# The last image's experts on all its tokens, with matrices in dead buffers, and the end of the run placed by a table of its own

## The chip, the cores and the metric

One core of one Trainium2 chip runs the kernel; the other cores are idle. The metric is device time of one execution in microseconds (us), as a median of runs. A core has five engines with queues of their own: PE (TensorE, matrix products), DVE (VectorE), ACT (ScalarE), POOL (GpSimd) and SP (SyncE, here used for transfers alone). Matrix products write to PSUM; everything else lies in SBUF or in DRAM.

## What is computed

Eight images of 128 channels and 32×32 pixels go through six residual layers: a deformable convolution, self-attention over pixels, then, with the 1024 pixels as tokens of 128 numbers, attention with a distance bias, a mixture of experts, linear attention (called layer3 below) and a second mixture of experts. The change is about the two mixtures, which are alike:

```
t = t + _L2_ffn_ref(_ln_t(t), gate_w, gate_b, W1, b1, W2, b2)

logits = xf @ gate_w + gate_b                      # 8 experts
probs = jax.nn.softmax(logits, axis=-1)
top2_vals, top2_idx = jax.lax.top_k(probs, 2)
cw = zeros((N, Ee)).at[arange(N)[:, None], top2_idx].add(top2_vals)
def step(acc, params):
    w1, bb1, w2, bb2, we = params
    h = jax.nn.gelu(xf @ w1 + bb1, approximate=False)
    y = h @ w2 + bb2
    return (acc + we[:, None] * y, None)
```

A token's weight `cw` is zero for all but two of the eight experts. An expert is a 128→256→128 network with biases, in float32.

## The kernel before

**Stages of an image.** The front is group norm, deformable convolution, both attentions; it fills the hooks G (0 to 52, beside the convolution) and X (0 to 77, beside the attentions). What comes after the attentions is cut into small steps, by threads: `gating` (layer norm, logits, softmax, ranks, then the two steps COUNT and ROUTE that give every token-expert pair its place), `send`, `experts`, `fetch`, `settle`, each for the first (l = 0, "a") and the second FFN (l = 1, "b"), and `layer3` with 34 steps between them. `rear` is the second FFN's fetch and settle and then the final transposes and the store of the image.

**Sorted blocks.** Of 1024 tokens with two experts each come 2048 pairs. POOL writes the normalised tokens into DRAM in the order of their experts (`send`, L664: sixteen indirect DMAs into `xs`). 23 blocks of 128 pairs (`NBLK`, with room for blocks that aren't full) are then worked off: SP fetches the blocks (`blocks_sb<-xs`, L575) and for every block its expert's matrices, 321 KB, into one of six slots of `wring` (`weights`, L556 and L557; the expert's number is read from `owner`). PE transposes the blocks (L967), multiplies (L981), ACT applies Gelu (L1251), PE multiplies again (L993), DVE adds the bias into `by` (L1611), SP stores `by` to `ys` (L586). POOL gathers the results by pair into `gotten` (`fetch`, L676: again sixteen indirect DMAs), and DVE adds them to the tokens with their probabilities (`settle` and `rear`, L1632 and L1643). For the settle of the second FFN the tokens lie in `tokC`, one tile for all images.

**Order.** The engines' programs are unrolled and every engine works in order, so the order written is the order run. `periods` (L466) lays periods p = 0 to 10 one after the other. In period p the front is that of image p; beside it run, at hooks given by lists (`GATE_A_AT`, `EXPERTS_A_AT` and so on, turned into places by `placed`), the first FFN of image p−1, layer3 and the second FFN of image p−2 and the rear of image p−3 (`g_sides`, `x_sides`). The last three periods have no front; the same lists run there with nothing between the steps, so image 7 passes its stages after image 6, period by period.

**PSUM.** Four half-banks of 128×512 floats (`RING`: pt, pv, 3a, 3b) are shared by all threads; `shared_banks` deals them out ahead, the least recently used first. PE waits for a bank in `claim` until its reader has called `released`.

**Waits around the change.** DVE's step 33 of layer3 (L1797) writes `tokC` and so waits for the final transposes (`final_T`) of the image before. `fetch` waits on POOL for all stores to `ys`; `first_blocks` on SP waits for `owned` and, ahead of the blocks, for all sixteen sends. In the last periods nothing is beside image 7's second FFN.

Of the kernel before, what the change touches and what calls it, by code (L numbers as in the profile page):

```python
# [20 lines left out]
P = 128  # L21
B = 8
# [23 lines left out]
MULTIPLY_AT = [-1, 0, 1, 1, 3, 3, 3, 6, 7, 7, 9, 10, 10, 11, 11, 13, 14, 15]  # L46
# [23 lines left out]
RINGW, STORES = 6, 3  # L70

# [15 lines left out]
EARLY_GATING, EARLY_LAYER3, LATE_GATING = 4, 3, 11  # L87
# [8 lines left out]
REAR_AT = [2, 2, 6, 8, 17, 19, 20, 20, 24, 24, 24, 25, 25, 25, 27, 27, 32, 32]  # L96
REAR_PLACES = placed(0, REAR_AT, G_HOOKS)
LAYER3_AT = [0, 0, 3, 3, 7, 7, 7, 8, 8, 12, 12, 12, 12, 12, 15, 15, 19, 20, 22, 23, 24, 25, 26, 28, 29, 29, 30, 30, 30, 31, 31]
LAYER3_PLACES = placed(EARLY_LAYER3, LAYER3_AT, G_HOOKS)
GATE_A_AT = [1, 4, 4, 4, 7, 7, 7, 9, 14, 17, 17, 20, 20, 22]  # L100
# [3 lines left out]
GATE_B_AT = [37, 40, 42, 44, 44, 46, 46, 46, 46, 52, 52]  # L104
GATE_B_PLACES = placed(0, GATE_B_AT, G_HOOKS)
LATE_GATE_AT = [0, 4, 8, 10, 12, 12, 14]
LATE_GATE_PLACES = placed(LATE_GATING, LATE_GATE_AT, X_HOOKS)
SEND_B_AT = [19, 19, 25, 25, 25, 27, 27, 27]
SEND_B_PLACES = placed(0, SEND_B_AT, X_HOOKS)
EXPERTS_A_AT = [1, 1, 3, 3, 3, 6, 8, 9, 10, 11, 13, 13, 15, 16, 17, 18, 19, 21, 22, 23, 24, 25, 26, 28, 29, 29, 29, 29]  # L110
EXPERTS_A_PLACES = placed(0, EXPERTS_A_AT, X_HOOKS)
FETCH_A_AT = [38, 38, 38, 40, 40, 43, 49, 58]
FETCH_A_PLACES = placed(0, FETCH_A_AT, X_HOOKS)
SETTLE_A_AT = [54, 54, 56, 56, 59, 59, 59, 66]
SETTLE_A_PLACES = placed(0, SETTLE_A_AT, X_HOOKS)
EXPERTS_B_AT = [41, 41, 41, 41, 42, 42, 43, 44, 45, 47, 48, 49, 53, 53, 54, 54, 55, 59, 60, 60, 61, 66, 71, 71, 71, 71, 71, 71]
EXPERTS_B_PLACES = placed(0, EXPERTS_B_AT, X_HOOKS)
EARLY_GATE_AT = [68, 68, 75, 76]
EARLY_GATE_PLACES = placed(0, EARLY_GATE_AT, X_HOOKS)
EARLY_LAYER3_AT = [71, 74, 77]  # L120
EARLY_LAYER3_PLACES = placed(0, EARLY_LAYER3_AT, X_HOOKS)
START_AT = [17, 22, 22, 32, 33, 36, 39, 39, 39, 44, 47, 49, 50, 51, 54, 55, 56, 58, 59, 59, 62, 63, 66, 66, 66, 68, 71, 72, 73, 73, 74]
START_PLACES = placed(0, START_AT, X_HOOKS)
FIRST_A = 1
FIRST_B = 28


def claims(thread, l, step):
# [14 lines left out]
    elif thread == "experts":  # L143
# [6 lines left out]
        if step == 0:  # L150
            yield "blocks", l, 0
    elif thread == "rear":
# [13 lines left out]
def shared_banks():  # L166
# [3 lines left out]
    def take(ring, keys):  # L170
        for key in keys:
            bank = min(ring, key=lambda b: used.get(b, -1))
            banks[key] = bank
            used[bank] = len(banks)

    for n in range(G_HOOKS):
        for thread, l, places in (("rear", 0, REAR_PLACES), ("layer3", 0, LAYER3_PLACES), ("gating", 1, GATE_B_PLACES),
                                  ("gating", 0, GATE_A_PLACES)):
            for step in places[n]:
                take(RING, claims(thread, l, step))  # L180
# [1755 lines left out]
```

## Time and profile before

| | us |
|---|---|
| median of 3 runs | 2657.48 (2654.15 to 2661.48) |
| profiled run, its own time | 2672.42 |
| its span in the trace | 2670.6 |
| PE busy | 1907.0 (71%) |
| DVE busy | 1487.5 (56%) |
| ACT busy | 1020.9 (38%) |
| POOL busy | 614.2 (23%) |

Shares are means over the whole span. The steady part, in which fronts and backs of several images overlap, and the end, in which fronts have run out, have different limits; the views by slice and by stretch keep them apart. Matmuls of float32 stand in the trace as two instructions each, so "x4" of 128x512 are two matmuls. In a row of a timeline the bracket gives the idle time ahead of it on that engine and what ended it.

### The profile page before, as it was taken

The numbers are of one execution on the slowest core, as the hardware profiler recorded it, in microseconds if no ns is written. First come the engines' busy times: TensorE is split into PE (matmuls) and PEld (weight loads), VectorE is DVE, ScalarE is ACT, GpSimd is POOL, SyncE is SP. The second block draws the span as 40 slices with busy tenths as digits, with TensorE's granted clock in tenths as the row PEclk, the third lists the DMA queues.
The fourth block names the chain that finished last, engine by engine and source line by source line (L and its number), as shares of the span: only waits on it lengthen the run. The fifth ranks groups of instructions, "written<-read, shape, count | busy, mean of one in ns | idle before, by whom it ended". The sixth has DMA issues, their size and how long they took to land.

```text
span 2670.6 us, 35713 instructions
## 1 busy us (share of the span) xinstructions
PE 1907.0 (71%) x10720; PEld 1511.4 (57%) x10720; DVE 1487.5 (56%) x3415; ACT 1020.9 (38%) x1800; POOL 614.2 (23%) x599
## 2 busy tenths in 40 slices
PE   3678777867788777877788777877788778544523
PEld 1555665656566655656566655656566666443422
DVE  2356556775467645775478645775478635731521
ACT  2034164426362436415362536415362534221211
POOL 0000202032203122332204122332204122432322
PEclk7989989988898889988899889988899889777757
DMA  7801951573457444673458444673449444155233
GB/s 242 183 1 52 214 145 58 133 181 111 122 144 176 137 137 134 151 192 99 126 143 196 133 132 134 155 187 102 123 141 199 123 132 112 35 162 144 74 103 104
DMA packets 278313, 358.64 MB, mean 134 GB/s; under 512 B 31328, under 2 KB 205376, under 8 KB 277824
## 3 DMA queue, kind: packets, MB, share of 16 engines
q1 hardware_dynamic: 260000, 314.63, 44.8%
q0 software_dynamic: 16384, 33.59, 4.5%
q10 hardware_dynamic: 1696, 7.66, 0.7%
q8 instruction: 103, 1.69, 0.3%
q14 instruction: 130, 1.06, 0.1%
HBM read 283.57 MB, written 72.19 MB: 133 GB/s over the span
## 4 chain that ended last, share of the span: by engine, by line
PE 30%; DVE 20%; ACT 10%; issue 10%; another core or an unknown queue 7%; DVEq 6%; DMA 5%; SPq 4%; ACTq 3%; POOL 3%; PEld 1%; PEldq 0%; POOLq 0%
PE pair L933 6%; PE pair L981 3%; PE pair L801 3%; PE pair L993 2%; PE pair L814 2%; ACT L1251 2%; ACT hidden_sb L1251 2%; PE pair L775 2%; DMA prob<-hats 2%; POOL gotten L676 2%; SPq L486 2%; PE pair L941 2%; DVE dist L1445 2%; PE pair L727 2%
## 5 line engine op out<-in xcount | busy, mean ns | idle before, releaser
L814 PE MATMUL pair<-dist,thirds 128*128 128x256 f32 (+6 forms) x1440 | 306.4, 364 | 83.3 <-DVE dist L1445 70.0
L1251 ACT ACTIVATE hidden_sb<-pair,wring 128x128 f32<-128x128 f32 x736 | 211.3, 368 | 385.5 <-PE pair L981 244.7
L814 PEld LDWEIGHTS pair<-dist,thirds 128*128 128x128 f32 x1440 | 262.0, 208 | 138.1 <-DVE dist L1445 77.4
L981 PE MATMUL pair<-turned_sb,wring 128*128 128x128 f32 x1472 | 238.1, 308 | 124.9 <-DVEq L1599 58.1
L981 PEld LDWEIGHTS pair<-turned_sb,wring 128*128 128x128 f32 x1472 | 208.9, 214 | 175.8 <-DVEq L1599 84.2
L933 PE MATMUL pair<-vt,dist 128*128 128x128 f32 x2048 | 279.3, 294 | 35.1 <-DVEq L1548 32.3
L676 POOL DMA_INDIRECT gotten<-ys,row x256 | 252.1, 985 | 212.4 <-DMA ys<-by 138.3
L933 PEld LDWEIGHTS pair<-vt,dist 128*128 128x128 f32 x2048 | 265.7, 209 | 54.0 <-DVEq L1548 42.1
L993 PE MATMUL pair<-wring,hidden_sb 128*128 128x128 f32 x1472 | 216.8, 295 | 55.9 <-DVE tnF L1567 20.4
L1445 DVE TENSOR_TENSOR dist<-dist,prob 128x1024 f32<-128x1024 f32 x144 | 175.9, 1241 | 117.6 <-DMA dist<-hats 58.4
L993 PEld LDWEIGHTS pair<-wring,hidden_sb 128*128 128x128 f32 x1472 | 199.9, 209 | 71.3 <-issue 56.8
L633 POOL TENSOR_TENSOR rstdF<-varF,mhalf 128x4 f32<-128x4 f32 x32 | 32.9, 1027 | 813.3 <-DVE varF L1495 813.2
L1611 DVE TENSOR_TENSOR by<-pair,wring 128x256 f32<-128x256 f32 x192 | 79.1, 412 | 252.2 <-PE pair L993 133.7
L664 POOL DMA_INDIRECT xs<-tnF,row x128 | 143.3, 1120 | 256.4 <-DVEq L1727 178.2
L664 POOL DMA_INDIRECT xs<-tnB,row x128 | 124.5, 973 | 325.4 <-DVEq L1727 286.7
L1554 DVE TENSOR_REDUCE nmax<-pair 128x1 f32<-128x1024 f32 x128 | 156.6, 1224 | 68.8 <-PE pair L941 38.1
L1158 ACT ACTIVATE thirds<-pair 128x768 f32<-128x768 f32 x96 | 77.8, 811 | 272.0 <-PE pair L801 233.0
L925 PE MATMUL pair<-early_sb,prob 128*128 128x128 f32 x1024 | 153.2, 280 | 26.8 <-issue 11.4
L1223 ACT ACTIVATE prob<-pair,nmax 128x1024 f32<-128x1024 f32 x128 | 142.6, 1114 | 71.5 <-DVE nmax L1554 64.9
L801 PE MATMUL pair<-early_sb,xrows 128*128 128x384 f32 x384 | 152.1, 520 | 19.8 <-ACT thirds L1158 14.4
L1211 ACT ACTIVATE dist<-pair 128x512 f32<-128x512 f32 x128 | 76.4, 597 | 211.9 <-PE pair L925 127.5
L941 PE MATMUL pair<-qk 128*128 128x512 f32 x256 | 131.3, 639 | 21.5 <-issue 17.7
(210 smaller groups left out, 2980.3 us busy)
## 6 DMA issues: line engine op xcount, KB each, us to landing
dist<-hats SPq DMA_DIRECT2D x576, 128.0 KB
wring<-wa SPq DMA_DIRECT2D x184, 321.0 KB
wring<-wb SPq DMA_DIRECT2D x184, 321.0 KB
prob<-hats SPq DMA_DIRECT2D x288, 128.0 KB
hats<-dist SPq DMA_DIRECT2D x40, 512.0 KB, 3.6
ys<-by SPq DMA_DIRECT2D x80, 256.0 KB
blocks_sb<-xs SPq DMA_DIRECT2D x32, 512.0 KB, 6.6
blocks_sb<-xs SPq DMA_DIRECT2D x16, 448.0 KB, 8.2
```

Of the source, the lines that this page charges most:

```text
L664: pool.indirect_dma_start(xs[l], bass.IndirectOffsetOnAxis(row[l][r][:, j:j + 1], 0), tn[:, j, :], None)\
L676: pool.indirect_dma_start(got[r][:, j, :], None, ys[l], bass.IndirectOffsetOnAxis(row[l][r][:, j:j + 1], 0))\
L801: last = pe.matmul(pair[1][:, 512 * c:512 * c + 384], xn[:, (2 * d + c) * P:(2 * d + c + 1) * P], const("w0")[:, t * 384:(t + 1) * 384], s ...
L814: last = pe.matmul(pair[0][:, a:b], z[k // 3 % 2][:, c, k % 3, :], rhs(a, b), start=bank not in opened, stop=final, skip_group_check=True)
L925: last = pe.transpose(psum[bank][:, t * P:(t + 1) * P], pr[j % 3][:, (4 * h + t) * P:(4 * h + t + 1) * P], ident)
L933: last = pe.matmul(psum[bank][:, 0:P], prT[j % 2][:, t, :], vt[:, t, :], start=(t == 0), stop=(t == NT - 1))
L941: last = pe.matmul(pair[j % 2][:, h * 512:(h + 1) * 512], queries[:, j * P:(j + 1) * P], keys[:, h * 512:(h + 1) * 512], start=True, stop= ...
L981: last = pe.matmul(psum[bank][:, to:to + P], wring[:, r, h * P:(h + 1) * P], bT[b0 // 4 % 2][:, (b % 4) * P:(b % 4 + 1) * P], start=True, ...
L993: last = pe.matmul(psum[bank][:, to:to + P], hid[b % 4][:, h * P:(h + 1) * P], wring[:, b % RINGW, W2_AT + h * C:W2_AT + (h + 1) * C], sta ...
L1251: last = act.activation(hid[b % 4][:, h * P:(h + 1) * P], psum[bank][:, of:of + P], ACT.Gelu, bias=wring[:, b % RINGW, B1_AT + h:B1_AT + h ...
L1445: dve.tensor_tensor(slot, slot, windows(k, half), ALU.mult).then_inc(sem("hat_ready"), 1)
L1554: dve.tensor_reduce(nmax[:, j:j + 1], pair[j % 2][:, :], AX.X, ALU.max, negate=True)\
```

## The change

1. `periods` now lays p = 0 to 7 only. The attention hooks of the last of these, and all that follows it, take their side work from a table, `TAIL_AT`: for each thread, FFN and age of the image a list of hooks 0 to 184 (`tail_side`); hooks from 78 on have no front. The lists for the other periods are shifted by some hooks.
2. Image 7 has no send, sorted blocks, fetch or settle in either FFN. Its CHOOSE step leaves rank as (rank < 1.5) × probability, which is `cw`, and COUNT and ROUTE aren't placed. In their stead a thread `dense` of 38 steps runs all eight experts on all 1024 tokens: 32 hidden matmuls of 128×512 with Gelu on ACT, 16 groups of eight 128×128 matmuls for the outputs (a unit is half of the tokens for one expert), each added to the tokens on DVE with its column of `cw` (four operations a unit), and at the end `cw` times the second biases.
3. The matrices of all experts, 128×514 numbers each, are fetched whole by SP (`load`), eight transfers a layer, into `thirds` and `prob`, buffers of the front, once the attentions have read them. The hidden values go into `dist`, another one.
4. Images 6 and 7 have token tiles of their own for layer3's result (`tokE`, `tokF`, in place of `xc` and `ximg`), and layer3's q, ret and squares of these images lie in `dist`; L1797's wait for `final_T` is left out for image 6 and 7.
5. Half-banks are dealt out by image over the whole run, not once for all periods. Some semaphores that keep SP and POOL in step have new names.

```diff
-SEND_A_AT = [22, 25, 26, 26, 26, 29, 34, 43]
+SEND_A_AT = [28, 32, 34, 34, 36, 36, 44, 44]
...
+TAIL_AT = {
...
+    ('layer3', 0, 0): [137, 139, 140, 140, 142, 145, 145, 145, 145, 145, 145, 145, 145, 146, 149, 150, 150, 153, 154, 155, 158, 158, 159, 159, 159, 159, 159, 159, 159, 159, 160, 161, 161, 161],
...
+    ('load', 0, 0): [78],
+    ('load', 1, 0): [93],
...
+TAIL_HOOKS = 185
...
+        def matrices(l, e):
+            if l == 0:
+                return thirds[:, e * DCOLS:(e + 1) * DCOLS]
+            if e < 5:
+                return prob[:, e * DCOLS:(e + 1) * DCOLS]
+            return thirds[:, (e + 3) * DCOLS:(e + 4) * DCOLS]
+        row2 = [prob[0:E, 5 * DCOLS + l * C:5 * DCOLS + (l + 1) * C] for l in range(2)]
+        cwT = xrows[0:E, 0:N]
+        hidden4 = [dist[:, 512 * r:512 * (r + 1)] for r in range(4)]
+        def tokens(m):
+            return tokC if image(m) < B - 2 else (tokE, tokF)[image(m) - B + 2]
...
-            for p in range(B + 3):
+            for p in range(B):
                 period((None, p), p)
+            for n in range(X_HOOKS, TAIL_HOOKS):
+                tail(n)
...
# SP
+            def load(l):
+                sp.wait_ge(sem("prob_T"), 32 * B - (16 if l == 0 else 0))
+                if l:
+                    sp.wait_ge(sem("whole_in"), 16 * E)
+                for e in range(E):
+                    sp.dma_start(matrices(l, e), experts_in[l][e, :, 0:DCOLS]).then_inc(sem("whole_in"), 16)
+                if l:
+                    for n in range(2):
+                        sp.dma_start(row2[n], experts_in[n][:, 0, B2_AT:B2_AT + C]).then_inc(sem("whole_in"), 16)
...
# PE
+            def dense(m, l, step):
+                xT = (tnTA, tnTB)[l]
+                def hidden(t):
+                    e, h, c = t // 4, t // 2 % 2, t % 2
...
+                    claim(bank)
+                    pe.matmul(psum[bank], matrices(l, e)[:, c * P:(c + 1) * P], xT[:, h * 512:(h + 1) * 512], start=True, stop=True)\
+                        .then_inc(sem("part"), 1)
+                def outputs(u):
+                    pe.wait_ge(sem("part_gelu"), l * PARTS + 2 * u + 2)
...
+                    claim(bank)
+                    for j in range(4):
+                        for c in range(HC):
+                            at_ = W2_AT + c * C
+                            last = pe.matmul(psum[bank][:, j * P:(j + 1) * P], hidden4[2 * (u % 2) + c][:, j * P:(j + 1) * P],
+                                             matrices(l, u // 2)[:, at_:at_ + C], start=(c == 0), stop=(c == HC - 1))
+                    last.then_inc(sem("whole"), 1)
...
# ACT
+                    act.wait_ge(sem("part"), l * PARTS + t + 1)
+                    if u >= 2:
+                        act.wait_ge(sem("whole"), l * PARTS // 2 + u - 1)
...
+                    released(act.activation(hidden4[2 * (u % 2) + c], psum[bank], ACT.Gelu, bias=bias), bank)
...
# DVE
+                        if image(m) == B - 1:
+                            dve.scalar_tensor_tensor(rankh, rankh, 1.5, lgh, ALU.is_lt, ALU.mult).then_inc(sem(f"chosen{l}"), 1)
+                            continue
...
-                    if later(at(m, 1, 0)):
+                    if 0 < image(m) < B - 2:
                         dve.wait_ge(sem("final_T"), at(m, 2, 0))
...
+                    dve.wait_ge(sem("whole"), l * PARTS // 2 + u + 1)
+                    for j in range(4):
+                        t = 4 * h + j
+                        last = dve.scalar_tensor_tensor(to[:, t, :], psum[bank][:, j * P:(j + 1) * P], rank[l][:, t, e:e + 1],
+                                                        src[:, t, :], ALU.mult, ALU.add)
+                    released(last, bank)
```

The order of the engines' instructions shows the change at three places. The first is SP's queue behind the last two stores of image 5's second FFN. Before, the weights of the next image's blocks follow (first `wa`, the first FFN's, of which the six of `first_blocks` begin here):

```order
L586 DMA ys<-by 128x4x128
L586 DMA ys<-by 128x3x128
L556 TENSOR_LOAD owner
L556 ISA x2
L557 ISA
L557 DMA wring<-wa 128x642
```

And now at the same place, where `wa` and `wb` are the experts' matrices of the first and the second FFN:

```order
L700 DMA ys<-by 128x4x128
L700 DMA ys<-by 128x3x128
L712 DMA thirds<-wa 128x514 x8
L712 DMA prob<-wb 128x514 x5
L712 DMA thirds<-wb 128x514 x3
L715 DMA prob<-wa 8x128
L715 DMA prob<-wb 8x128
L670 TENSOR_LOAD owner
L670 ISA x2
L671 ISA
L671 DMA wring<-wb 128x642
```

The first FFN's weights and blocks of image 7 have gone from the queue; both layers' whole matrices stand there, ahead of image 6's second FFN.

The second place is PE behind image 7's layer3, from the logits of its second gating. Before (L1026 are the logits, L1035 to L1039 the counts and places, of which the middle ones read alike):

```order
L1026 MATMUL pair<-late_sb,tnTB 128x8 x4
L1035 MATMUL pair<-chosenb,count_sb 128x64
L1036 MATMUL pair<-chosenb,count_sb 128x64
L1039 MATMUL pair<-chosenb,count_sb 128x56
...
L1039 MATMUL pair<-chosenb,count_sb 128x8
L967 MATMUL pair<-early_sb,blocks_sb 128x128 x4
L981 MATMUL pair<-turned_sb,wring 128x128 x8
L993 MATMUL pair<-wring,hidden_sb 128x128 x4
L967 MATMUL pair<-early_sb,blocks_sb 128x128 x4
```

And now (L895 are the final transposes of image 6, from its tile `xc`; L1244 turns `cw`; L1225 are hidden matmuls, L1235 outputs):

```order
L1160 MATMUL pair<-late_sb,tnTB 128x8 x4
L895 MATMUL pair<-early_sb,xc 128x128 x4
L1244 MATMUL pair<-early_sb,rankb 8x128 x8
L1225 MATMUL pair<-tnTB,prob 128x512 x4
L1235 MATMUL pair<-prob,dist 128x128 x8
L1225 MATMUL pair<-tnTB,prob 128x512 x2
L1235 MATMUL pair<-prob,dist 128x128 x8
```

Two hidden matmuls and eight output matmuls repeat from here, always with the next unit's hidden matmuls ahead of a unit's outputs.

The third place is the end of POOL's queue. Before (L633 and L638 are powers for the norms; the sends and fetches from the first row on are image 6's second, then image 7's):

```order
L664 DMA xs<-tnB,row 2944x128 x16
L676 DMA gotten<-ys,row 128x128 x16
L638 TENSOR_TENSOR rstdB<-varB,mhalf 128x8
L676 DMA gotten<-ys,row 128x128 x6
L653 TENSOR_TENSOR tokD<-tokD,tnB 128x1024
L676 DMA gotten<-ys,row 128x128 x10
L633 TENSOR_TENSOR rstdB<-varB,mhalf 128x4 x2
L664 DMA xs<-tnB,row 2944x128 x16
L676 DMA gotten<-ys,row 128x128 x16
```

And now:

```order
L808 DMA gotten<-ys,row 128x128 x10
L765 TENSOR_TENSOR rstdB<-varB,mhalf 128x4 x2
L796 DMA xs<-tnB,row 2944x128 x16
L770 TENSOR_TENSOR rstdB<-varB,mhalf 128x8
L785 TENSOR_TENSOR tokD<-tokD,tnB 128x1024
L808 DMA gotten<-ys,row 128x128 x16
L765 TENSOR_TENSOR rstdB<-varB,mhalf 128x4 x2
```

The queue now ends with the powers of image 7's second gating, behind the sixteen fetches of image 6; image 7's own fetches and sends (64 indirect DMAs in both FFNs) are gone.

## Rows read from the trace of the kernel before

**Rows 1.** The page's busy tenths and granted PE clock in 40 slices.

```profile
PE   3678777867788777877788777877788778544523
...
PEclk7989989988898889988899889988899889777757
```

**Rows 2.** Windows: stretch, length, busy us (instructions) by engine, clock, DMA share, GB/s.

```profile
core 0: us, PE busy (x) PEld busy (x) DVE busy (x) ACT busy (x) POOL busy (x), PEclk, DMA share, GB/s
1980.00:2280.00 300.00, 232.25 (x1354) 189.03 (x1353) 177.96 (x417) 119.44 (x212) 76.43 (x74) 0.87 0.52 135
2288.70:2345.30 56.60, 23.61 (x105) 16.59 (x103) 41.22 (x102) 12.74 (x17) 33.26 (x33) 0.66 0.17 48
...
2537.00:2585.70 48.70, 6.47 (x33) 5.40 (x33) 15.21 (x69) 4.22 (x6) 17.54 (x18) 0.52 0.28 90
2585.70:2637.90 52.20, 34.28 (x207) 30.06 (x207) 8.98 (x18) 13.21 (x46) 0.00 (x0) 0.86 0.54 150
2637.90:2670.60 32.70, 1.97 (x8) 1.57 (x8) 4.91 (x16) 1.20 (x2) 15.19 (x16) 0.50 0.16 48
360.00:420.00 60.00, 55.05 (x441) 50.76 (x441) 32.31 (x73) 44.39 (x83) 1.57 (x2) 0.99 0.43 120
```

**Rows 3.** Timeline of PE: start, us, line, operation, count [idle before <-releaser]; image 7.

```profile
2585.73 1.12 PE L967 MATMUL pair<-early_sb,blocks_sb 128*128 128x128 f32 x4 [29.62 <-DMA blocks_sb<-xs]
...
2631.84 2.72 PE L993 MATMUL pair<-wring,hidden_sb 128*128 128x128 f32 x12
...
2664.88 1.97 PE L761 MATMUL pair<-early_sb,tokC 128*128 128x128 f32 x8 [30.32 <-DVEq L1643]
```

**Rows 4.** Timeline of POOL: first and last of image 7's second fetches.

```profile
2637.93 0.98 POOL L676 DMA_INDIRECT gotten<-ys,row  x1 [57.58 <-DMA ys<-by]
...
2656.75 0.95 POOL L676 DMA_INDIRECT gotten<-ys,row  x1 [0.30 <-issue]
```

**Rows 5.** Timeline of SP's queue: image 5's last stores, weights beside sends.

```profile
2279.77 3.05 SPq L586 DMA_DIRECT2D ys<-by  x2
...
2391.06 10.59 SPq L557 DMA_DIRECT2D wring<-wa  x4
```

**Rows 6.** DMA issues: out<-in, queue, count, KB, us from issue to landing.

```profile
late_sb<-late ACTq DMA_DIRECT2D x1, 1858.0 KB, 10.5
```

**Rows 7.** Timeline of DVE: layer3 and gating of images 6 and 7, last settle.

```profile
2317.23 0.22 DVE L1698 TENSOR_REDUCE total<-pair 128x8 f32<-128x64 f32 x1
...
2344.05 1.23 DVE L1797 TENSOR_TENSOR tokC<-tokD,tnB 128x1024 f32<-128x1024 f32 x1 [6.46 <-remote]
...
2508.01 0.69 DVE L1744 TENSOR_TENSOR qk<-pair,early_sb 128x512 f32<-128x512 f32 x1 [0.17 <-PE pair L1058]
...
2535.76 1.23 DVE L1797 TENSOR_TENSOR tokC<-tokD,tnB 128x1024 f32<-128x1024 f32 x1 [1.17 <-ACT tnB L1295]
...
2555.38 0.18 DVE L1688 TENSOR_SCALAR chosenb<-rankb 128x32 bf16<-128x32 f32 x1 [0.43 <-issue]
...
2559.11 0.34 DVE L1726 TENSOR_REDUCE row<-picked 128x8 int32<-128x64 f32 x2
...
2659.26 5.45 DVE L1632 SCALAR_TENSOR_TENSOR tokC<-gotten,share,tokC 128x128 f32<-128x128 f32 x16 [24.37 <-DMA gotten<-ys,row]
```

**Rows 8.** Timeline of PE: three consecutive groups in an attention, two later ones.

```profile
2259.22 1.88 PE L941 MATMUL pair<-qk 128*128 128x512 f32 x4
2260.94 1.95 PE L933 MATMUL pair<-vt,dist 128*128 128x128 f32 x16
2262.72 1.04 PE L925 MATMUL pair<-early_sb,prob 128*128 128x128 f32 x8
...
2528.09 3.78 PE L747 MATMUL pair<-hidden_sb,kvm 128*128 128x512 f32 x4 [1.90 <-DVEq L1775]
...
2587.67 3.79 PE L981 MATMUL pair<-turned_sb,wring 128*128 128x128 f32 x16 [0.83 <-DVEq L1599]
```

**Rows 9.** Timeline of ACT: an eviction of 128x512 from PSUM.

```profile
2542.44 0.60 ACT L1124 ACTIVATE tnTB<-pair 128x512 f32<-128x512 f32 x1 [5.52 <-PE pair L761]
```

More of the change, by code:

```diff
@@ L151, in claims @@
             yield "blocks", l, 0
+    elif thread == "dense":
+        if step < 2:
+            yield "cwT", l, step
+        elif step < 2 + PARTS:
+            yield "part", l, step - 2
+        if 5 <= step < 37 and step % 2:
+            yield "whole", l, (step - 5) // 2
+        if step >= 36:
+            yield "bias2", l, step - 36
     elif thread == "rear":
@@ L181, in shared_banks, with steps @@
[L181 to L191 removed]
+    def steps(p, n, table):
+        for thread, l, places, age in table:
+            if 0 <= p - age < B:
+                for step in places[n]:
+                    take(p - age, claims(thread, l, step))
@@ L464, in early1, with periods @@
                 mid1_step(n - ATTENTION_HOOKS + EARLY1_STEPS)
-        def periods(period):
-            for p in range(B + 3):
+        def periods(period, tail):
+            for p in range(B):
                 period((None, p), p)
+            for n in range(X_HOOKS, TAIL_HOOKS):
+                tail(n)
         @block.sync
@@ L598, in period @@
                     far_hats(m)
+                side = g_sides(m, p, nothing, nothing, nothing, nothing, first_blocks, experts)
+                for n in range(CONV_HOOKS):
+                    side(n)
                 if there(p, -1):
@@ L601, in period @@
                     load_image(back(m, -1))
+                for n in range(CONV_HOOKS, G_HOOKS):
+                    side(n)
+                side = x_sides(m, p, nothing, nothing, nothing, first_blocks, experts, nothing, nothing, start, tail)
                 for n in range(X_HOOKS):
@@ L685, in start @@
                     rsqrt(m, "S", "gn0", 1)
+            tail = tail_side(rear, layer3, gating, send, nothing, nothing, fetch, nothing, nothing, nothing)
             def period(m, p):
-                side = g_sides(m, p, rear, layer3, gating, send)
+                side = g_sides(m, p, rear, layer3, gating, send, nothing, nothing)
                 for n in range(G_HOOKS):
@@ L692, in period @@
                     side(n)
-                side = x_sides(m, p, layer3, gating, send, nothing, nothing, fetch, nothing, start)
+                side = x_sides(m, p, layer3, gating, send, nothing, nothing, fetch, nothing, start, tail)
                 for n in range(X_HOOKS):
@@ L1800, in period @@
+            tail = tail_side(rear, layer3, gating, nothing, nothing, experts, nothing, settle, nothing, dense)
             def period(m, p):
                 front = there(p, 0)
-                side = g_sides(m, p, rear, layer3, gating, nothing)
+                side = g_sides(m, p, rear, layer3, gating, nothing, nothing, experts)
                 if front:
@@ L1811, in period @@
                     side(CONV_HOOKS + step)
-                side = x_sides(m, p, layer3, gating, nothing, nothing, experts, nothing, settle, start)
+                side = x_sides(m, p, layer3, gating, nothing, nothing, experts, nothing, settle, start, tail)
                 if front:
```

327 lines of the change are left out of this document (227 added, 100 removed).

## The prediction

> **What bounds the kernel now.** I read the page's forty slices first [rows 1]. PE is busy seven to eight tenths of nearly every slice, so PE is the engine that sets the steady part; in the last six slices (66.8 us each, some 400 us) it falls to 5, 4, 4, 5, 2 and 3. The busy time by stretch says what is left there [rows 2]. From 1980 to 2280 PE works 232.25 of 300 us. In the last three stretches, from 2537.00 to 2670.60, it works 6.47 + 34.28 + 1.97 = 42.7 of 133.6 us, and no other engine works more: only image 7 is alive, and its second FFN is one chain. The rows of that chain show what PE waits for [rows 3]: its first block matmul waits 29.62 us, for `blocks_sb<-xs`, and the two final transposes wait 30.32 us. POOL stood 57.58 us until the last `ys` store had landed and then issued sixteen fetches, one by one, from 2637.93 to 2656.75 + 0.95 = 2657.7, before DVE could settle for 5.45 us [rows 3, 4, 7]. So the end is bound neither by PE's work nor by bandwidth, but by the sequence gating, send through DRAM, sorted blocks, fetch through DRAM, settle. I therefore sum along that chain, image 7's second FFN and what must come before it.
>
> **The change part by part.** The sum goes against the profiled run: span 2670.6, its own time 2672.42, 1.8 us around the span. The median of the runs shown is 2657.48 (2654.15 to 2661.48), 0.9944 of 2672.42; I scale by that at the end.
>
> *Steady periods.* The shifted tables and the banks chosen per image swap groups of two to eight matmuls locally on PE; no instruction is added or removed there. The only queue that moves visibly is POOL's: four sends instead of two stand ahead of a `rstdB` power, some 2 us at about 1 us an indirect transfer [rows 4], while the blocks they feed have until the attention section begins. PE has 68 of 300 us idle in a steady period [rows 2], so a swap can win or lose. I take 0 and bound it by ±4 us in each of seven periods, ±28 in all; the cover for the 2 us is the other work of the running front, and without it they cost 7 × 2 = 14. Renamed semaphores and the queue bookkeeping cost nothing: no engine does less or more work by them.
>
> *Loads.* Sixteen transfers of 128×514 floats (263 KB, 2.1 MB a layer) stand on SP behind image 5's last `ys` stores, which are issued by 2279.77 + 3.05 = 2282.8 [rows 5]. `late_sb`, 1858 KB in one transfer, landed in 10.5 us [rows 6], so a layer takes 10.5 × 2.1/1.86 = 11.9 us alone. First layer: 2295 to, at half that rate, 2307; it is wanted from about 2336, so the load hides behind layer3 of image 6. Queued behind them on SP are only image 6's own weights and blocks. What they can cost is image 5's fetch, which runs at the same moment and on which layer3 of image 6 depends: four weight issues in a group beside a train of sends held SP 10.59 us, where two stores took 3.05 [rows 5], 8 us more than their like. I take 0 and keep +8 for the range. *In words of the Trainium skill ("Trainium Kernel Development and Optimization", Key Constraints), DMAs from SP, ACT and POOL share the same 16 engines and interleave; by that the loads would slow the fetch, and the end would come up to 8 us later. The 10.59 us row agrees with that rule.*
>
> *(a) Tokens of image 6 after layer3.* DVE finishes them at 2344.05 + 1.23 = 2345.3, after a wait of 6.46 us that is 1.17 in image 7's pass (2535.76) [rows 7]: that difference, 5.3, is the wait for the final transposes of image 5, out of the way because image 6 has its own token tile. Between layer3's steps DVE also did count and route of image 7 (from 2317.23), which in the other pass take from 2555.56 to 2559.45, 3.9 us [rows 7]; they are gone. 2345.3 − 5.3 − 3.9 = **2336.1**.
>
> *(b) First FFN of image 7, dense, on PE until image 6's sorted blocks.* Price of a unit (half of the tokens, one expert): two 128×512 and eight 128×128 matmuls. From the starts of consecutive groups at the upper clock, two 128×512 take 1.72 (2259.22 to 2260.94) and eight 128×128 take 1.78 (to 2262.72): 3.5 us [rows 8]. ACT's Gelu of 128×512 goes by an eviction of that shape, 0.60 [rows 9], two per unit; DVE's four accumulations by the settle's 5.45/16 = 0.34 each, 1.35 per unit [rows 7]. Both lie under 3.5, and four half-banks suffice for three claims a unit, so PE sets the pace. By the order 31 hidden matmuls, 14 output groups and 8 short ones stand ahead of the sorted blocks: 31 × 0.86 + 14 × 1.78 + 1.8 = 53.4, with image 6's gating, as PE worked in the stretch from 2537.00, 6.5 [rows 2], and 3 for a start at the lower clock: 62.9, **2399.0**. Does the other branch come later? In image 7's pass the first block followed the tokens by 2585.73 − 2537.0 = 48.7 [rows 3, 7] (tokens end at 2535.76 + 1.23); 2336.1 + 48.7 = 2384.8. No, so PE is last here.
>
> *(c) Sorted blocks of image 6.* Image 7's took from 2585.73 to 2631.84 + 2.72 = 2634.6, 48.8 us [rows 3]. Between them now lie the rest of the dense part (0.86 + 3.56 + 1.8 = 6.2) and the first half of layer3 of image 7 (some 7). PE was idle 17.9 of 52.2 us in that stretch [rows 2], which could take it all: 0 to 13, I take 8. **2455.8.**
>
> *(d) Second half of layer3 of image 7.* 2508.01 to 2537.0 is 29.0 [rows 7]; its last tokens don't wait, so I take 28: **2483.8**. POOL has the sixteen fetches of image 6 ahead of the next gating's `rstdB`. They start 2637.93 − 2634.6 = 3.3 after the last blocks and take 19.8 [rows 3, 4]: 2455.8 + 23.1 = 2478.9, 5 us early. That wait is what is late next if layer3 gets shorter.
>
> *(e) Gating of image 7.* 2537.0 to 2555.56 is 18.6 [rows 7], and image 6's settle and final transposes now share DVE and PE: 22. **2505.8.**
>
> *(f) Dense second FFN.* 16 × 3.5 + 8 short matmuls 1.8 + bias 1.8 + 3.5 of lower clock at the start (PE comes out of a stretch at 0.52 [rows 2]): 63.1. **2568.9.** *(g)* Bias addition 1, then from the final transposes to the end 2670.6 − 2664.88 = 5.7 [rows 3]: **2575.6**.
>
> So 95 us go: send, weights, fetch and settle of image 7 leave the path, and its PE work grows. With 1.8 around the span 2577.4, times 0.9944 = 2563.
>
> **The rivals.** *Lower clock through the dense parts (slower).* Every unit hands four banks round between PE, ACT and DVE; if each claim waits a little, PE could be granted the lower of its two clocks (1.2 instead of 2.4 GHz), at which two 128×512 take 3.78 and eight 128×128 3.79, 7.57 a unit [rows 8]. All 32 units lie on the path: 32 × 4.07 = +130, 2693. It decides against the change when a unit costs more than 3.5 + 95/32 = 6.5 us, that is when some 70% of the dense work runs at the lower clock. For it: PE enters both parts from stretches at 0.66 and 0.52 [rows 2]. Against it: the sorted blocks hand the same four banks round, PE was busy only 34.28 of 52.2 us there and still had 0.86; in a denser stretch (360 to 420, 55.05 of 60) it had 0.99. *The Trainium skill ("TensorE: Matmul & The Clock Gate", A second HAM failure mode: psum-queue depth-cycling) tells of a kernel whose clock oscillated because PE idled briefly between groups while it cycled through PSUM banks; by that this rival would come true. The 0.86 row speaks against it.* 0.05.
>
> *Partly so, or late loads.* A third of the dense work at the lower clock (+43), or the 8 us of the loads with 13 instead of 8 in (c) and as much again in (e): some 2590 to 2610, taken as 2600. For it: three threads share four banks there in orders that no row of before shows. 0.15.
>
> *The tables help everywhere.* 4 us in each of seven periods, 2535. For it: 68 idle us a period. Against it: only local swaps. 0.16.
>
> *Nothing comes of it.* The first rival in part: some 70% of the dense work at the lower clock gives all of the 95 back, 2657. That image 7 stays on the sorted chain can't be: no send, weight or fetch of it is left. 0.04.
>
> **How the numbers follow.** Forecast 2563 with a range of its own from 2540 to 2590, 0.60; 2535 0.16; 2600 0.15; no change 0.04; slower 0.05. The likeliest is 2563. For 8 in 10 I go down to 2520 (all of the tables' ±28 and some more from (c)) and up to 2606. About 0.3% (8 us) is what a measurement of this kernel tells from no change; faster by more than that 0.91, within it 0.04, slower 0.05.
>
> **What would show it.** Right: tokens of image 6 at about 2336, PE at 0.9 or more in both dense stretches with about 3.5 us a unit, sorted blocks of image 6 starting at about 2399 behind the dense matmuls and not waiting for `blocks_sb`, the second dense part some 63 us long and 6 to 7 us before the end. Wrong: output groups that wait for ACT's Gelu or a claim; a first dense matmul that waits for its matrices; POOL's power behind the fetches holding the last gating; image 7's attention ending other than at about 2289, which would be the steady tables' doing.

## The result and the profile after

The changed kernel takes 2526.36 us (median of 9 runs, 2517.0 to 2539.23), against 2661.5 us for the kernel before (10 runs, 2648.99 to 2671.51): a ratio of 0.950, with an interval from 0.9475 to 0.9525, 135 us less. The forecast was 2563 us with a range from 2520 to 2606. The profiled run took 2515.78 us, its span is 2514.0. Runs of one kernel differ by up to 23 us here, and of the two profiled runs the one before lies 11 us above its median and the one after 11 us below, so differences of the two profiles are told as such.

The page's slices of the changed kernel, which answer to [rows 1]:

```profile
PE   4778878787778777887778877887778877768749
...
PEclk7989989997899888997989988998899988889969
```

The hollow end is gone: only the first slice and the last but one are below 6. The windows of the changed kernel (stretch, length, busy us of PE, weight loads, DVE, ACT, POOL, clock, DMA share, GB/s), one steady period and then the tail cut at the steps of the prediction, answer to [rows 2]:

```profile
1552.65:1846.46 293.81, 227.57 (x1342) 181.85 (x1341) 184.89 (x426) 131.37 (x228) 76.86 (x74) 0.91 0.56 149
2228.10:2274.60 46.50, 22.86 (x99) 17.22 (x100) 39.17 (x91) 11.96 (x16) 20.51 (x19) 0.71 0.35 113
2274.60:2346.80 72.20, 59.90 (x336) 41.74 (x334) 31.98 (x126) 28.08 (x40) 17.52 (x18) 0.95 0.23 71
2346.80:2393.30 46.50, 37.90 (x279) 33.05 (x278) 19.43 (x59) 17.89 (x53) 4.03 (x2) 1.00 0.53 147
2393.30:2423.20 29.90, 9.79 (x45) 7.27 (x43) 17.64 (x20) 5.40 (x6) 16.34 (x16) 0.70 0.16 46
2423.20:2444.70 21.50, 7.68 (x32) 6.38 (x32) 16.83 (x68) 5.36 (x8) 2.08 (x2) 0.50 0.06 24
2444.70:2507.30 62.60, 62.54 (x352) 45.05 (x352) 20.08 (x68) 22.00 (x32) 0.00 (x0) 0.96 0.00 1
2507.30:2514.00 6.70, 2.00 (x9) 1.57 (x8) 0.69 (x1) 1.20 (x2) 0.00 (x0) 0.54 0.19 78
```

Two rows of the kernel before set the measure: a steady period between the same marks (the first value product of the second attention, of image 5 and of image 6), and everything behind the last attention of image 7:

```profile
1588.65:1889.01 300.36, 233.18 (x1342) 186.23 (x1341) 185.56 (x426) 131.48 (x228) 77.09 (x74) 0.89 0.55 145
2287.60:2670.60 383.00, 164.98 (x872) 138.63 (x872) 138.43 (x395) 75.41 (x184) 122.46 (x121) 0.68 0.37 107
```

After the change everything behind the last attention takes 2514.0 − 2228.1 = 285.9 us in place of 383.0: 97 us less. And the last attention ends at 2228.1 in place of 2287.6, 59.5 us earlier, where the prediction had put nothing. The two profiles differ by 156.6 us, the medians by 135; with the tail's 97 taken as it stands, the second part is 135 − 97 = 38 us in medians. It is spread over the steady periods: in the kernel before, the five with three images in flight take 305.6, 299.0, 299.4, 300.4 and 300.4 us, after the change 290.7, 289.6, 292.4, 293.8 and 289.9.

In the last dense stretch PE is busy 62.54 of 62.60 us at a clock of 0.96, and a unit takes what was forecast. PE's timeline there:

```profile
2454.36 1.88 PE L1225 MATMUL pair<-tnTB,prob 128*128 128x512 f32 x4
2456.07 1.95 PE L1235 MATMUL pair<-prob,dist 128*128 128x128 f32 x16
2457.86 1.88 PE L1225 MATMUL pair<-tnTB,prob 128*128 128x512 f32 x4
```

From one unit's first matmul to the next one's it is 3.50 us, 1.71 for the hidden part and 1.79 for the outputs, as the three groups of [rows 8] had said.

### The profile page after: what moved, and what is told of

It reads as the page before. It is cut to its first block, busy times and chain, and to the rows that moved or that the text cites. A ratio compares the mean times of both kernels' runs of the same rounds, so it can differ in the third digit from the quotient of the medians.

```text
span 2514.0 us, 35891 instructions
## 1 busy us (share of the span) xinstructions
PE 1925.0 (77%) x10992; PEld 1513.7 (60%) x10992; DVE 1493.3 (59%) x3449; ACT 1039.7 (41%) x1773; POOL 553.6 (22%) x535
## 4 chain that ended last, share of the span: by engine, by line
PE 32%; issue 18%; DVE 18%; ACT 7%; another core or an unknown queue 6%; DVEq 5%; DMA 5%; SPq 4%; POOL 3%; ACTq 2%; PEld 1%; PEldq 0%; POOLq 0%
PE pair L948 4%; PE pair L1067 4%; POOL gotten L808 2%; PE pair L1235 2%; PE pair L1225 2%; PE pair L1115 2%; PE pair L935 2%; DMA dist<-hats 2%; DVE dist L1642 2%; PE pair L861 2%; PE pair L881 2%; PE pair L1127 2%; PE pair L1075 2%; ACT L1433 1%
## 5 line engine op out<-in xcount | busy, mean ns | idle before, releaser
L1067 PE MATMUL pair<-vt,dist 128*128 128x128 f32 x2048 | 272.0, 289 | 37.9 <-DVEq L1745 33.4
L1067 PEld LDWEIGHTS pair<-vt,dist 128*128 128x128 f32 x2048 | 256.9, 203 | 61.5 <-DVEq L1745 51.0
L1433 ACT ACTIVATE hidden_sb<-pair,wring 128x128 f32<-128x128 f32 x644 | 184.8, 368 | 231.7 <-PE pair L1115 146.8
L808 POOL DMA_INDIRECT gotten<-ys,row x224 | 224.7, 1003 | 126.6 <-issue 65.8
L1115 PE MATMUL pair<-turned_sb,wring 128*128 128x128 f32 x1288 | 193.2, 295 | 54.8 <-DVEq L1796 29.4
L1115 PEld LDWEIGHTS pair<-turned_sb,wring 128*128 128x128 f32 x1288 | 172.4, 205 | 98.6 <-DVEq L1796 54.5
L1127 PE MATMUL pair<-wring,hidden_sb 128*128 128x128 f32 x1288 | 183.4, 287 | 57.1 <-issue 49.8
L1127 PEld LDWEIGHTS pair<-wring,hidden_sb 128*128 128x128 f32 x1288 | 167.3, 200 | 65.3 <-issue 60.6
L1751 DVE TENSOR_REDUCE nmax<-pair 128x1 f32<-128x1024 f32 x128 | 156.6, 1224 | 45.1 <-PE pair L1075 34.4
L796 POOL DMA_INDIRECT xs<-tnB,row x112 | 109.3, 976 | 321.1 <-DVEq L1927 288.7
L796 POOL DMA_INDIRECT xs<-tnF,row x112 | 125.5, 1120 | 237.3 <-DVEq L1927 164.5
L1808 DVE TENSOR_TENSOR by<-pair,wring 128x256 f32<-128x256 f32 x168 | 69.2, 412 | 163.9 <-remote 75.9
L1059 PEld LDWEIGHTS pair<-early_sb,prob 128*128 128x128 f32 x1024 | 121.9, 145 | 37.3 <-issue 13.8
```

The costliest lines, as they stand in the source:

```text
L796: pool.indirect_dma_start(xs[l], bass.IndirectOffsetOnAxis(row[l][r][:, j:j + 1], 0), tn[:, j, :], None)\
L808: pool.indirect_dma_start(got[r][:, j, :], None, ys[l], bass.IndirectOffsetOnAxis(row[l][r][:, j:j + 1], 0))\
L1059: last = pe.transpose(psum[bank][:, t * P:(t + 1) * P], pr[j % 3][:, (4 * h + t) * P:(4 * h + t + 1) * P], ident)
L1067: last = pe.matmul(psum[bank][:, 0:P], prT[j % 2][:, t, :], vt[:, t, :], start=(t == 0), stop=(t == NT - 1))
L1115: last = pe.matmul(psum[bank][:, to:to + P], wring[:, r, h * P:(h + 1) * P], bT[b0 // 4 % 2][:, (b % 4) * P:(b % 4 + 1) * P], start=True, ...
L1127: last = pe.matmul(psum[bank][:, to:to + P], hid[b % 4][:, h * P:(h + 1) * P], wring[:, b % RINGW, W2_AT + h * C:W2_AT + (h + 1) * C], sta ...
```

## The experiments

**Lists or banks.** The gain in the steady periods could come from the shifted lists or from the half-banks dealt by image. One run has the lists alone undone, the other has them alone.

```diff
# e1_old_lists, against the changed kernel (and thirteen lists more)
-SEND_A_AT = [28, 32, 34, 34, 36, 36, 44, 44]
+SEND_A_AT = [22, 25, 26, 26, 26, 29, 34, 43]
-SEND_B_AT = [18, 19, 19, 19, 22, 25, 25, 30]
+SEND_B_AT = [19, 19, 25, 25, 25, 27, 27, 27]
```

> The changed kernel with the hook lists of the kernel before in the steady periods (all fifteen lists, and the two numbers that belong to them); the tail's table, the dense experts of image 7 and the banks by image stay. In the profiles the front of image 7 ends 59.5 us earlier after the change (2228.1 against 2287.6), of which the tail can have no part. Theory: the lists did it; by the medians the steady part is worth 135 - 97 = 38 us, so this kernel takes about 2526 + 38 = 2564 us, 0.964 of the kernel before. Rival: the half-banks dealt by image over the whole run did it; then this kernel stays at 2526, 0.950.

Measured: 2571.34 us, 0.9614 (0.9582 to 0.9647) of the kernel before.

```diff
# e2_new_lists, against the kernel before (and fourteen lists more)
-SEND_B_AT = [19, 19, 25, 25, 25, 27, 27, 27]
+SEND_B_AT = [18, 19, 19, 19, 22, 25, 25, 30]
```

> The kernel before with the shifted hook lists of the change alone; periods, banks and the sorted blocks of image 7 as before. Theory (the lists): 2661 - 38 = 2623 us, 0.986 of before, or a little off that, since the same lists also place the last three periods. Rival (the banks): 2661, no change.

Measured: 2642.61 us, 0.9879 (0.9847 to 0.9912). Both say the lists: 0.0114 of 2661, some 30 us, taken away from the changed kernel, and 0.0121, some 32 us, given to the kernel before. The banks by image were not run alone. The first run keeps them and the tail and still gains 0.0386 of 2661, some 103 us, of which the tail's 97 leave about 6 for them.

**One part of the change alone.** The kernel before, with only image 7's second FFN made dense (`last_b` holds for that one alone; its sends, blocks and fetches are left out in the same way):

```diff
# e3_dense_b, against the kernel before
 def experts(m, l, step):
+    if last_b(m, l):
+        if step == EXPERT_STEPS - 1:
+            for n in range(38):
+                dense(m, l, n)
+        return
...
```

> The kernel before with one part of the change alone: image 7's second FFN on all tokens with matrices fetched whole into dead buffers; its first FFN, the lists and the periods as before. By the prediction's price of 3.5 us a unit: image 7's weights are there at 2555.6 in the profile of before, then 63.1 for the dense part and 6.7 for the end: 2625.4 in place of 2670.6, so 45 us less, 0.983 of before. By the rival of the lower clock (7.6 us a unit) the dense part takes 128: 20 us more than before, 1.007.

Measured: 2625.22 us, 0.9808 (0.9772 to 0.9843), 52 us less by the medians of that chip (2676.84 before); the forecast 0.983 lies in the interval. Its windows, from the weights to the bias and from there to the end:

```profile
2558.08:2619.91 61.83, 61.82 (x352) 44.73 (x352) 20.06 (x67) 22.06 (x32) 0.00 (x0) 0.97 0.00 1
2619.91:2626.00 6.09, 1.10 (x8) 0.86 (x8) 0.69 (x1) 1.20 (x2) 0.00 (x0) 0.76 0.21 86
```

61.8 and 6.1 us, where 63.1 and 6.7 were forecast. The rival of the lower clock falls here as in the changed kernel.

**A stall in the first dense stretch.** Between 2311 and 2330 of the changed kernel the units break off. PE's and DVE's rows there:

```profile
2320.31 1.80 PE L1235 MATMUL pair<-thirds,dist 128*128 128x128 f32 x14 [1.09 <-ACTq L1490]
2322.99 0.27 PE L1235 MATMUL pair<-thirds,dist 128*128 128x128 f32 x1 [0.88 <-issue]
2324.38 0.27 PE L1235 MATMUL pair<-thirds,dist 128*128 128x128 f32 x1 [1.12 <-issue]
```

```profile
2315.94 1.13 DVE L2015 SCALAR_TENSOR_TENSOR tokD<-pair,ranka,tokD 128x128 f32<-128x128 f32 x4 [6.98 <-PE pair L1235]
2328.69 2.35 DVE L2015 SCALAR_TENSOR_TENSOR tokD<-pair,ranka,tokD 128x128 f32<-128x128 f32 x8 [11.62 <-remote]
```

By PE's rows the group that DVE's second row waits for (2312.86) ended at 2314.8. But the profile models the ends of matmuls, and the trace records the semaphore update of that group at 2328.67, 0.02 us before DVE starts. PE itself gave out single matmuls of one group more than a microsecond apart. POOL sends image 6's pairs from 2305.89 to 2325.94, and SP fetches six blocks' weights beside them. The run holds these back:

```diff
# e4_late_weights, SP's first_blocks, for image 6's second FFN alone
+late = l == 1 and image(m) == B - 2
+if late:
+    sp.wait_ge(sem(f"sent{l}"), 256 * at(m, 1, 1))
 for b in range(RINGW):
     weights(m, l, b)
-sp.wait_ge(sem(f"sent{l}"), 256 * at(m, 1, 1))
+if not late:
+    sp.wait_ge(sem(f"sent{l}"), 256 * at(m, 1, 1))
```

> The changed kernel, but SP fetches the first six weights of image 6's second FFN only when its sixteen sends have landed, not beside them. In the changed kernel PE, ACT and DVE all lose some 14 us between 2311 and 2330, while POOL sends and SP fetches these weights. Theory: the weights' traffic beside the sends makes that stall; then the dense stretch between the tokens and the sorted blocks shrinks from 72 to about 60 us, the blocks come some 5 us later, and the total is 0 to 8 us shorter (2518 to 2526). Rival: the sends alone make it; then the stretch stays at 72, the blocks wait for late weights, and the total is 5 to 10 us longer.

Measured: 0.9485 (0.9449 to 0.9521), no difference to the changed kernel. In its trace the tokens are there at 2291.2 and the sorted blocks begin at 2360.7, 69.5 us in place of 72.2. DVE and, last row, the end of the sends on POOL:

```profile
2342.44 1.13 DVE L2019 SCALAR_TENSOR_TENSOR tokD<-pair,ranka,tokD 128x128 f32<-128x128 f32 x4 [13.06 <-remote]
```

```profile
2341.55 0.96 POOL L800 DMA_INDIRECT xs<-tnB,row  x1 [0.30 <-issue]
```

With no weights beside the sends DVE still stands for 13 us, to 0.1 us of the end of the last one. So the weights' traffic is at most a small part of the stall, and the train of sends is enough for it. The rival was right in that, though the blocks were not late.

**Which lists.** The lists in three groups, each put back alone, with the changed kernel run beside them:

> The changed kernel itself again, as the mark for the three runs beside it on the same chip: 0.950 of the kernel before. The kernel with the old lists stood at 0.961, so the lists are worth some 0.011 or 30 us.

> The changed kernel with two lists of the kernel before: where the next image's start steps stand beside the attentions, and where the convolution's matmuls stand against its hats. Theory (one group of lists makes the 30 us): it is the group that moves POOL's trains, and this kernel loses nothing, 0.950. Rival (spread): a third of it is lost here, some 10 us, 0.954.

> The changed kernel with five lists of the kernel before: the two lists of sends, the first FFN's fetch and settle, and the rear. Theory (POOL's trains of sends and fetches and what they hold up): most of the 30 us is lost, 20 or more, 0.958 or above. Rival (spread): a third, 10 us, 0.954.

> The changed kernel with the remaining eight lists of the kernel before: layer3, both gatings and both experts, with the numbers that belong to them; these place PE's side work. Theory (POOL's trains): little is lost, 5 us or less, 0.952. Rival (PE's side work fills the front's gaps better): 20 or more, 0.958. Rival (spread): a third, 0.954.

| kernel | median, us | ratio | interval |
|---|---|---|---|
| e5_again, the changed kernel | 2523.71 | 0.9491 | 0.9464 to 0.9517 |
| g1_front, start and convolution lists of before | 2528.67 | 0.9509 | 0.9482 to 0.9536 |
| g2_moves, sends, fetch, settle and rear lists of before | 2544.82 | 0.9553 | 0.9523 to 0.9583 |
| g3_work, layer3, gating and experts lists of before | 2532.58 | 0.9509 | 0.9482 to 0.9536 |

The lists that move POOL's trains lose 0.0062, some 16 us; the other two groups 0.0018 each, which this many runs can't tell from nothing. So the theory is right in its sign and too large in its size: 16, not 20 or more.

**What a train costs in a steady period.** The same stop of all engines as in the tail stands in every period of the changed kernel. POOL, DVE, PE and ACT in one of them:

```profile
1797.51 1.03 POOL L796 DMA_INDIRECT xs<-tnB,row  x1 [42.87 <-DVEq L1927]
...
1814.16 0.97 POOL L796 DMA_INDIRECT xs<-tnB,row  x1 [0.31 <-issue]
1835.09 1.04 POOL L765 TENSOR_TENSOR rstdF<-varF,mhalf 128x4 f32<-128x4 f32 x1 [19.95 <-DVE varF L1692]
1836.33 1.03 POOL L796 DMA_INDIRECT xs<-tnB,row  x1 [0.20 <-issue]
```

```profile
1801.79 0.42 DVE L1808 TENSOR_TENSOR by<-pair,wring 128x256 f32<-128x256 f32 x1 [0.69 <-PE pair L1127]
1813.14 0.16 DVE L1761 RECIPROCAL rinv<-rsum 128x1 f32<-128x1 f32 x1 [10.93 <-remote]
1813.39 0.35 DVE L1764 TENSOR_SCALAR tnF<-pair,rinv 128x128 f32<-128x128 f32 x1
```

```profile
1800.90 1.95 PE L1067 MATMUL pair<-vt,dist 128*128 128x128 f32 x16
...
1804.40 1.05 PE L1115 MATMUL pair<-turned_sb,wring 128*128 128x128 f32 x8
1813.88 2.05 PE L1127 MATMUL pair<-wring,hidden_sb 128*128 128x128 f32 x8 [8.43 <-issue]
```

```profile
1802.24 1.14 ACT L1433 ACTIVATE hidden_sb<-pair,wring 128x128 f32<-128x128 f32 x4
1815.99 0.60 ACT L1393 ACTIVATE dist<-pair 128x512 f32<-128x512 f32 x1 [12.61 <-remote]
```

Fourteen sends run from 1797.51 to 1815.13, one each 1.28 us, and two follow behind a power at 1836.33. From 1805.5 to 1813.1 no one of the three engines works, and all go on within 2 us of the train's end.

The three do not stand each for itself. By PE's row the product that DVE's reciprocal waits for (L1067) ended at 1802.85, but the trace records its semaphore update at 1813.12, 10.3 us later and 0.02 before DVE starts. ACT's row of 1815.99 waits in the same way for an update of a PE matmul that by its row ended at 1803.29 and that is recorded at 1815.97. PE then waits for the half-bank that DVE's row of 1813.39 frees at 1813.74. So what comes late is the word of PE's completed matmuls.

How late it comes goes with the length of the train. This is a train of sixteen in the kernel before, with the end of the product's row at 1842.15 and DVE's start 14.6 us later, and the one of twelve that e6_paced (the next run) keeps in its last period, where the product ends at 2073.29 and DVE starts 9.2 us later:

```profile
1840.20 1.95 PE L933 MATMUL pair<-vt,dist 128*128 128x128 f32 x16
...
1856.76 0.17 DVE L1564 RECIPROCAL rinv<-rsum 128x1 f32<-128x1 f32 x1 [6.72 <-remote]
```

```profile
2071.34 1.95 PE L1069 MATMUL pair<-vt,dist 128*128 128x128 f32 x16
...
2082.50 0.16 DVE L1763 RECIPROCAL rinv<-rsum 128x1 f32<-128x1 f32 x1 [9.75 <-remote]
```

In all, five trains of sixteen in the kernel before give 14.3 to 14.9 us (one of fifteen 12.6), five of fourteen in the changed kernel 10.3 to 11.8 (one of thirteen 4.4), and trains of four in e6_paced 1.2 to 3.2. The next run breaks these trains of the second FFN's sends up: POOL follows the attention.

```diff
# e6_paced, POOL's part of a period
 for n in range(X_HOOKS):
+    if n % 3 == 0 and 18 <= n <= 30:
+        pool.wait_ge(sem("prob_T"), inst(m, 0, 2 * NT, 2 * (n // 3 - 3) + 2))
...
-SEND_B_AT = [18, 19, 19, 19, 22, 25, 25, 30]
+SEND_B_AT = [18, 18, 21, 21, 24, 24, 27, 30]
...
-    ('send', 1, 2): [7, 7, 12, 12, 22, 26, 26, 35],
+    ('send', 1, 2): [18, 18, 21, 21, 24, 24, 27, 30],
```

> The changed kernel, with POOL made to follow the attention in its second FFN's sends: at each third hook from 18 to 30 POOL waits for an earlier tile of the front's first attention, and two or four sends stand between two such waits, so that no train of fourteen runs off at once. In the traces PE, DVE and ACT stand still for about 10 us in the back part of such a train and go on when it ends (1800.7 to 1812.3 in one profile of the changed kernel, train from 1794.6 to 1812.1). Theory: the length of the train makes the stall; then 5 to 8 us are saved per image, 35 to 55 in all, 2470 to 2490 us, 0.930 to 0.938 of the kernel before. Rival: the sends cost their time however they are spaced; then 0.950 within 0.003, or worse by the later blocks.

Measured: 2482.45 us, 0.9271 (0.9242 to 0.9299), 59 us less than the changed kernel by the ratios (0.9491 in e5_again), a little more than the theory's 35 to 55. POOL (first sends behind each wait) and DVE in a period of this kernel:

```profile
1773.83 1.03 POOL L796 DMA_INDIRECT xs<-tnB,row  x1 [44.72 <-PE pair L1061]
...
1779.96 0.97 POOL L796 DMA_INDIRECT xs<-tnB,row  x1 [1.27 <-PE pair L1061]
...
1787.11 0.97 POOL L796 DMA_INDIRECT xs<-tnB,row  x1 [2.35 <-PE pair L1061]
...
1794.75 0.97 POOL L796 DMA_INDIRECT xs<-tnB,row  x1 [2.84 <-PE pair L1061]
```

```profile
1779.60 0.16 DVE L1763 RECIPROCAL rinv<-rsum 128x1 f32<-128x1 f32 x1 [3.65 <-remote]
...
1793.07 0.16 DVE L1763 RECIPROCAL rinv<-rsum 128x1 f32<-128x1 f32 x1 [3.98 <-PE pair L1069]
```

Gaps of 1.3 to 2.8 us behind each four sends are enough: DVE's longest idle time beside them is 4 us in place of 10.9, though the same sends are made, by the same engine, into the same place. The theory of the long train stands.

**The sends' lists alone.** 

> The changed kernel with two lists of the kernel before, those of the sends of both FFNs. With those and three more (fetch, settle, rear) it stood at 0.955, 16 us above the changed kernel. Theory: the sends carry it, since the new lists break off the last two of sixteen sends of the second FFN and the last four of the first (trains of 14 and 12 for 16 and 14), and the engines go on when the train ends, 2.5 us earlier per train: 0.955. Rival: the fetch, settle and rear lists carry it: 0.950.

Measured: 2579.74 us, 0.9641 (0.961 to 0.9673). That is 40 us, more than all lists together, so this run doesn't divide the 16 us. Its trace says why: the old list of the first FFN's sends, with the new list of the rear, puts sends on POOL ahead of the rear's last two fetches, which then wait for the routing and with them the settle. It shows what one list's place among the others is worth, not the price of a train.

**More of it, and without the change.** 

```diff
# e8_paced_more, against e6_paced
+    if n in (48, 51, 54, 57):
+        pool.wait_ge(sem("prob_exp"), inst(m, 1, NT, (n - ATTENTION2_AT) // 3))
...
-FETCH_A_AT = [40, 43, 47, 50, 50, 58, 66, 66]
+FETCH_A_AT = [45, 45, 48, 48, 51, 51, 54, 57]
...
 def send(m, l, part):
+    if part and l == 1 and image(m) == B - 2:
+        pool.wait_ge(sem("part"), 16 + 2 * part)
```

> The kernel with the paced sends, and in addition the first FFN's fetches made to follow the second attention (two or four at a time, each behind the exponential of an earlier tile; the settle four to eight hooks later), and image 6's last sends in the tail made to follow the dense matmuls, two per unit. In the kernel with paced sends the fetch trains still show PE, DVE and ACT idle together for about 6 us (1822.6 to 1842.5 in its profile), the tail's sends 6.5. Theory (any long train of indirect transfers stalls the engines): 4 to 6 us per image and 6 in the tail are saved, 30 to 45 us, 2440 to 2455, 0.911 to 0.916 of the kernel before. Rival (only trains of sends stall them, the fetches' idle time is waiting for other things): 6 us at most, 0.925.

Measured: 2454.25 us, 0.9214 (0.9181 to 0.9247): 15 us less than e6_paced by the ratios, whose intervals just touch, between theory and rival. In its trace the sixteen fetches come as four, ten and two, so a train of ten is left. And a good part of the gain stands in the tail, where image 6's sends now follow the dense matmuls in twos. Image 6's tokens are there at 2220.8, the units go through at 3.5 us without a break, and the sorted blocks begin 63.8 us later, now behind their own transfer; in e6_paced it is 72.3 us:

```profile
2284.60 1.12 PE L1107 MATMUL pair<-early_sb,blocks_sb 128*128 128x128 f32 x4 [5.20 <-DMA blocks_sb<-xs]
```

From image 6's tokens to the end of the run it is 233.4 us in place of 239.9, so 6.5 of the 15 us lie in the tail and some 8 or 9 are left for the fetches and the later settle. PE's word is late beside trains of fetches too: in the changed kernel a matmul that by its row ended at 1872.21 has its update recorded at 1880.16, with the train of sixteen fetches running to 1877.4. What such a train costs a steady period was not settled.

> The kernel before with the paced sends of the second FFN alone, where a front runs beside them. Theory (the length of the trains costs the kernel before what it costs the changed one): 40 to 60 us less, 0.978 to 0.985. Rival (the gain needs the rest of the change, whose lists leave room for it): within 10 us, 0.996 to 1.004.

The edit is that of e6_paced in the kernel before, where a front runs beside. Measured: 2586.64 us, 0.971 (0.9683 to 0.9737), 77 us less, more than the theory's 40 to 60. The steady period that took 300.36 us takes 287.33 there:

```profile
1525.21:1812.54 287.33, 225.58 (x1343) 182.41 (x1342) 185.19 (x426) 131.46 (x228) 75.93 (x74) 0.91 0.58 152
```

PE's busy time falls too, from 233.2 to 225.6 us for the same matmuls, at a mean clock of 0.91 in place of 0.89.

## Why the prediction was right, and where it missed

The direction, the cause of most of the gain and the price of the dense work were right; one term, the steady periods, was wrong by 38 us in medians, more than the ±28 that the prediction allowed it, and two terms of the tail were off by some 10 us each, in opposite directions. So the time lies outside the forecast's own range of 2540 to 2590 and only just inside the wide one, 6 us above its lower end.

| step, from the end of the last attention | forecast, us | measured, us |
|---|---|---|
| (a) tokens of image 6 | 48.5 | 46.5 |
| (b) to image 6's sorted blocks | 62.9 | 72.2 |
| (c) the sorted blocks | 56.8 | 46.5 |
| (d) rest of layer3, image 7 | 28 | 29.9 |
| (e) gating, image 7 | 22 | 21.5 |
| (f) dense second FFN | 63.1 | 62.6 |
| (g) to the end | 6.7 | 6.7 |
| sum | 288.0 | 285.9 |

The forecast column takes the prediction's times from 2287.6 on.

(a) DVE's step writes image 6's tokens into their own tile with no wait for `final_T`, which was the step's claim. The loads of the matrices, issued from 2226.91 on, delayed nothing that these 46.5 us show; the 8 us of the prediction's range were not needed. *By the sentence of the Trainium skill that the prediction named ("Trainium Kernel Development and Optimization", Key Constraints), fetches and loads share the DMA engines; in the 46.5 us, 2 less than the sum without it, no such cost can be seen.*

(b) PE was the last to be ready, as forecast: its first block transposes at 2346.77 stand behind dense matmuls with no idle time ahead of them. The units ran at 3.5 us with a clock of 0.95. What was missing is the stall from 2311 to 2330, where one unit's 3.5 us of work took from 2314.8 to 2329.9, 15.1 us. e4 showed that it comes with the sends of image 6 and without the weights, and with the same sends in twos e8 has no stall and takes 63.8 us in place of 72.3. The prediction had taken these sends as work beside PE's. Against the sum they cost 9.3 us.

(c) was sized too long by 10.3. The prediction let 8 us of the added dense and layer3 work lengthen the sorted blocks. None did: 46.5 us hold 279 matmul instructions, where the row of before has 207 in 52.2. The stretch comes behind a busy one and runs at a clock of 1.00, not 0.86, and the added matmuls fill gaps; how much each of the two gave was not measured. (b) and (c) cancel, and that the sum of the tail came within 2.1 us is luck to that extent.

(d) to (g) are as forecast within 2 us. POOL's fetch of image 6 ended at 2418.1, before the power for the last gating was wanted (2424.98), so the wait named as next to be late was not met, by 7 us.

*Steady periods* is the step that failed. The prediction took PE as what sets them, saw POOL's queue move, priced it by the issuing engine's own time, 1 us a send, and took 0 with ±28 for the whole. e1 and e2 show 30 to 32 us for the lists, and g2 gives half of that to the lists that move POOL's trains; with POOL's train held to four at a time 59 us (e6) and 77 us (e9) more appear. So a train's price is not POOL's 1.28 us a send but what PE, DVE and ACT lose while it runs, and that depends on its length. That the new lists' 16 us come from the shorter train (fourteen and two for sixteen) fits, as PE's word is some 3 to 4 us less late in five periods, but was not shown: e7, meant for it, mixed in a second effect. Where the other 14 or so of the 30 us lie was not settled either; g1 and g3 put at most a few in each group.

Of the rivals, *the tables help everywhere* (2535, at 0.16) came nearest to what happened. *Lower clock* did not happen: the dense stretches had 0.95 and 0.96, and e3's 0.97. *The rule of the Trainium skill on oscillation while PSUM banks are cycled ("TensorE: Matmul & The Clock Gate", A second HAM failure mode: psum-queue depth-cycling) did not apply here: with four half-banks going round, PE was busy 62.54 of 62.60 us.*

## What to carry to other kernels

The end of a pipelined run is a chain, and there work that looks wasteful (all experts on all tokens) can beat a path through DRAM. With the end's own table it was worth 97 of 383 us, and its price could be read beforehand from two matmul shapes at the right clock. When a change moves a queue of indirect transfers, look at what the other engines do during the train and price that; the issuing engine's own time says little. The version with sends and fetches paced by the attention's progress (e8_paced_more, 0.9214) beats both kernels, and pacing the sends alone is worth 77 us in the kernel before.

## What the hardware showed that was not expected

While a long train of indirect sends from POOL runs, one each 1.28 us, PE, DVE and ACT come to a stop together. In the period shown, with fourteen sends, this begins some 5 to 8 us into the train (DVE from 1802.2, PE from 1805.5) and ends with it. The records of the semaphores put the lateness on PE's side: with fourteen or sixteen sends the update of the attention's product comes 10 to 15 us behind the modelled end of its row, and the other two wait for such updates. ACT's own updates come at once: behind its activation from 2317.35 to 2318.04, inside the tail's train, the update is recorded at 2318.08. The lateness needs no weight traffic (e4: DVE idle for 13.06 us, to the train's end) and is 3.2 us at most with trains of four and gaps of 1.3 to 2.8 us (e6). In the tail's train PE gives out matmuls of one group singly, more than 1 us apart.

*The Trainium skill ("GPSIMD Engine Reference", Specifications) says that POOL shares its SBUF interfaces with VectorE.* A hold of DVE alone does not account for the rows, as DVE waits for PE's updates there and ACT does too (12.61 us idle). Nor do the engines seem to lack instructions: from 1803.9 to 1819 the view of the DMA queues has packets of the queues q0 and q1 alone and none of the two of kind "instruction" (the last of those lies at 1802.9). Whether PE's matmuls themselves stand or only the word of their end is held up stays open, and with it the cause: no run separated the transfers from the issuing of them.
